# u*B of two of every twelve n: a TensorE product with diagonals of B in place of scaled and turned copies of u

**Profiler page.** One profiled execution on the slowest core, in us unless ns is written; L12 is line 12 of the kernel. 1 busy time (PEld: TensorE's weight loads), 2 busy tenths in 40 slices (PEclk: granted clock), 3 DMA queues, 4 the chain that ended last, 5 costly groups with the idle time before them and its releaser, 6 DMA issues.

```text
span 4290.9 us, 89597 instructions
## 1 busy us (share of the span) xinstructions
PE 3846.1 (90%) x24432; PEld 2878.7 (67%) x24432; DVE 3328.3 (78%) x4406; ACT 3101.5 (72%) x5450; POOL 2878.3 (67%) x2357
## 2 busy tenths in 40 slices
PE   6888899988999899998999889998899989999764
PEld 4665677755777567765678557776587756876521
DVE  6996589974999569985899749996599867997422
ACT  6995499945998369964899449993599737995300
POOL 4995199942999259971799519993399826996100
PEclk9999899989999899998999989998999989999798
DMA  4112044421444224441344304442144413443053
GB/s 138 53 52 64 14 142 156 149 87 52 145 152 135 65 86 153 152 132 38 117 156 149 116 32 136 152 152 77 56 153 152 130 58 107 148 151 121 23 193 138
DMA packets 181985, 480.58 MB, mean 112 GB/s; under 512 B 23056, under 2 KB 25872, under 8 KB 165264
## 3 DMA queue, kind: packets, MB, share of 16 engines
q1 hardware_dynamic: 169360, 435.86, 31.1%
q0 software_dynamic: 12416, 42.21, 2.9%
HBM read 407.67 MB, written 61.93 MB: 109 GB/s over the span
## 4 chain that ended last, share of the span: by engine, by line
PE 61%; issue 12%; ACT 11%; DVE 9%; POOL 5%; ACTq 0%; POOLq 0%; DVEq 0%; DMA 0%
PE ps L562 14%; PE ps L551 12%; PE ps L454 12%; PE ps L471 9%; PE ps L488 5%; ACT v_tok L841 5%; POOL hC L1327 5%; DVE hs L1136 3%; ACT dA L801 3%; PE ps L708 2%; PE ps L463 1%; PE ps L510 1%; PE ps L698 1%; DVE rs L1193 1%; PE ps L621 1%
## 5 line engine op out<-in xcount | busy, mean ns | idle before, releaser
L1327 POOL TENSOR_TENSOR hC<-hs,c_bc 128x512 f32<-128x512 f32 x2048 | 2548.2, 1306 | 158.1 <-DVE hs L1136 149.6
L1136 DVE TENSOR_TENSOR_SCAN hs<-dA,ps 128x512 f32<-128x512 f32 x2048 | 2357.6, 1203 | 91.4 <-PE ps L562 60.0
L841 ACT ACTIVATE v_tok<-x1T,b_tok 128x512 f32<-128x512 f32 x2048 | 1405.3, 711 | 46.9 <-PE ps L562 31.9
L801 ACT ACTIVATE dA<-dtT,a_neg 128x508 f32<-128x508 f32 x2048 | 1417.1, 709 | 12.0 <-DVE hs L1136 7.3
L562 PE MATMUL ps<-ident,v_tok 128*128 128x128 f32 x8192 | 1248.9, 275 | 84.2 <-DVE hs L1136 66.2
L562 PEld LDWEIGHTS ps<-ident,v_tok 128*128 128x128 f32 x8192 | 971.0, 141 | 503.9 <-issue 253.7
L551 PE MATMUL ps<-ident,hC 128*128 128x128 f32 x8192 | 1246.2, 275 | 47.9 <-POOL hC L1327 14.5
L551 PEld LDWEIGHTS ps<-ident,hC 128*128 128x128 f32 x8192 | 944.2, 140 | 121.4 <-POOL hC L1327 116.1
L471 PE MATMUL ps<-w_gu,x2T 128*128 128x512 f32 x1216 | 632.4, 621 | 12.9 <-DVE x2T L1035 12.1
L1343 POOL TENSOR_TENSOR v_tok<-alibi,negm 128x2048 f32<-128x2048 f32 x32 | 144.4, 4514 | 414.3 <-DVE hs L1190 343.2
L488 PE MATMUL ps<-w_down,hT 128*128 128x512 f32 x608 | 308.8, 601 | 13.2 <-ACT hT L779 13.2
(11 more groups left out here) (156 smaller groups left out, 3174.6 us busy)
## 6 DMA issues: line engine op xcount, KB each, us to landing
c_bc<-c_dram SPq DMA_DIRECT2D x512, 256.0 KB, 3.4
w_gu<-in_gu SPq DMA_DIRECT2D x128, 1024.0 KB, 6.9
w_down<-in_down SPq DMA_DIRECT2D x128, 512.0 KB, 3.8
xg<-xs_dram SPq DMA_DIRECT2D x120, 260.0 KB, 3.7
ys_dram<-pbc SPq DMA_DIRECT2D x120, 256.0 KB, 3.4
x_raw<-in_x SPq DMA_DIRECT2D x8, 1024.0 KB, 7.2
dA<-in_ctx SPq DMA_DIRECT2D x8, 1024.0 KB, 5.3
uT<-k_one SPq DMA_DIRECT2D x128, 64.0 KB, 2.0
```

Source lines behind the costliest of these rows:

```text
L801: act_fn(dA[:, c, :, 1:P], dtT[:, c, :].rearrange("p (b t) -> p b t", b=GB)[:, :, 1:P], ACT.Exp, scale=a_neg[:, c, bass.ds(n, 1)]).then_in ...
L841: act_fn(v_tok[:, slot, b, :], u_tok[:, b, :], ACT.Copy, scale=b_tok[:, b, bass.ds(n, 1)]).then_inc(v_act, 1)
L1136: v.tensor_tensor_scan(hs[:, c, :], dA[:, c, :, :].rearrange("p b t -> p (b t)"), bank(4 + (DC * j + c) % 3), 0.0, ALU.mult, ALU.add).then ...
L1327: g_.tensor_tensor(hC[:, c, :], hs[:, c, :], c_bc[:, j % AHEAD, :], ALU.mult).then_inc(hc_done, 1)
```

**Timings so far.**

| | before |
|---|---|
| median of 3 runs | 4294.9 us |
| the profiled execution | 4292.6 us, span 4290.9 us |
| TensorE matmul busy | 3846.1 us (90%) |
| VectorE busy | 3328.3 us (78%) |
| ScalarE busy | 3101.5 us (72%) |
| GpSimd busy | 2878.3 us (67%) |
| scaling of u, ScalarE, 128x512, x2048 | 1405.3 us busy, mean 711 ns |
| exponent for dA, ScalarE, 128x508, x2048 | 1417.1 us busy, mean 709 ns |
| softmax exponent, ScalarE, 128x128, x256 | 76.5 us busy, mean 387 ns |
| turning of the scaled u, TensorE, x8192 | 1248.9 us busy, mean 275 ns |
| turning of the products with C, TensorE, x8192 | 1246.2 us busy, mean 275 ns |

**Computes.**

```python
xn    = (x - mu) / sqrt(var + 1e-5) * norm_w + norm_b
proj  = xn @ x_proj_w.T
delta, B_ssm, C_ssm = split(proj, [128, 128 + 64])
delta = softplus(delta @ dt_proj_w.T + dt_proj_b)
A     = -exp(A_log)
# for every step t, with h of shape (batch, d, n):
dA = exp(dt[:, :, None] * A)
h  = dA * h + dt[:, :, None] * b[:, None, :] * xt[:, :, None]
y  = einsum('bdn,bn->bd', h, c)
```

**Modification.** For j = 2 and j = 8 of each round of twelve, ScalarE scales only the 128x128 identity by B_n, for each of the four sequences, and so writes a matrix with B_n on its diagonal. TensorE multiplies u, in blocks of 128 tokens by 128 channels, by that matrix, in place of turning a scaled copy. The result, u B_n with channels on the partitions, is in the same PSUM bank. The head and the other ten n of a round are as before.

```diff
+BY_DIAG = (2, 8)
...
                 for b in range(GB):
                     if c == 0:
                         pe.wait_ge(v_act, GB * (i * NS + n) + b + 1)
-                    r = nc.tensor.transpose(bank(k_bank)[:, b * P:(b + 1) * P],
-                                            v_tok[:, j % 2, b, c * P:(c + 1) * P], ident[:, :])
+                    if j - HN in BY_DIAG:
+                        r = mm(bank(k_bank)[:, b * P:(b + 1) * P], u_tok[:, b, c * P:(c + 1) * P],
+                               v_tok[:, j % 2, b, 0:P], start=True, stop=True)
+                    else:
+                        r = nc.tensor.transpose(bank(k_bank)[:, b * P:(b + 1) * P],
+                                                v_tok[:, j % 2, b, c * P:(c + 1) * P], ident[:, :])
                 r.then_inc(ub_ready, 1)
...
-            def scale_u(i, n, slot, b):
+            def scale_u(i, n, slot, b, diag=False):
 
                 if b == 0:
                     act.wait_ge(ub_ready, DC * (i * NS + n) + 4)
-                act_fn(v_tok[:, slot, b, :], u_tok[:, b, :], ACT.Copy,
+                act_fn(v_tok[:, slot, b, 0:P] if diag else v_tok[:, slot, b, :], ident[:, :] if diag else u_tok[:, b, :], ACT.Copy,
                        scale=b_tok[:, b, bass.ds(n, 1)]).then_inc(v_act, 1)
 
-            def scan_slot(i, n, j, c, last):
+            def scan_slot(i, n, j, c, last, diag=False):
 
                 exps(i, n, c)
                 if not last:
                     for b in ((), (0, 1), (2,), (3,))[c]:
-                        scale_u(i, n + 1, (j + 1) % 2, b)
+                        scale_u(i, n + 1, (j + 1) % 2, b, diag)
...
-                        scan_slot(i, HN + r * RN + j, j, c, last and j == RN - 1)
+                        scan_slot(i, HN + r * RN + j, j, c, last and j == RN - 1, j + 1 in BY_DIAG)
```

**After the run.** The kernel now needs 2.2% more time.

The kernel went from a median of 4292.85 us to 4385.14 us (4381.36 to 4396.19, 4 runs each): a ratio of 1.0216, with a 95% interval of 1.0188 to 1.0244. It is 92 us slower. The profiled execution has a span of 4384.7 us.

A forecast was written before the change was run, and what follows sets the result against it. Bound by 35 scan rounds with expert tiles, four engines nearly even: TensorE's 60.3 + 4.0 = 64.3 us per round against 62.2 gives 73 us, 140 at most; with a little added, 4375 us, between 4330 and 4420.

The forecast's parts named there:

- TensorE's extra instructions: Scan stage: each float32 product is two TensorE instructions, adding 4.0 us per round, so TensorE needs 64.3 us against 62.2 now.
- V's projection: Source of the product's price: its 16 products of 128x128x128 are 32 instructions in 3.73 us, 0.233 us each.
- ScalarE's relief: Scan stage: eight narrower writes save ScalarE some 2.4 us per round, a gain not on the path once TensorE leads.
- 1.9 us of TensorE's idle time per round: Scan rounds: idle time taken up by added work; if some stays through waits for PSUM banks, loss reaches 140 us at most.
- a little: Allowance on top of the 73 us over 35 rounds, for idle time that stays while TensorE waits for scans.
- four engines are nearly even: Scan rounds of 62.2 us: TensorE works 60.3, ScalarE 61.2, VectorE 59.9, GpSimd 59.7.
- The strongest way to the other side: TensorE catches up, ScalarE sets the pace; round falls towards 59.9 us, kernel about 4230 us; chance of over 0.5% faster 0.07.
- The first group, without tiles: The group without expert tiles has room on TensorE and is held by GpSimd, so it hardly moves.

**Why the prediction was right.**

The forecast was 4375 us, between 4330 and 4420, with TensorE's extra instructions as the reason. Measured were 4385.1 us, 92 us or 2.2% over the kernel before.

The main cause is shown. A float32 product of 128x128 by 128x128 is two instructions on TensorE, and a transpose of the same size is one: four products take 0.89 us, four transposes 0.44. With the products alone, and ScalarE's scaling at full width as before, the kernel took 4388.6 us; with the narrow writes alone and transposes it took 4290.6 us beside 4294.6 of the kernel before. Making each transpose twice, with no product at all, lengthened the scans of all groups by 89.7 us, against 94.6 in the change. (These three kernels leave u B_n out for the two n.) The Trainium skill, in "Perfetto Trace Analysis", section "Transposes", asks that logical transposes be done as transposes and not as standard matmuls; the trace agrees, with the factor of two above. "FP8 and Floating Point Precision", section "TensorE Precision Notes" of the Trainium skill, counts four passes of the array for true float32. The trace fits that, by an estimate: at 2.4 GHz, the level of a granted clock of 1.00, 0.223 us for a product of 128 columns are 4.2 cycles per column, and 0.109 us for a float32 transpose are 2.0. So against a transpose the product costs twice, not four times, and that measured ratio is the one to use for this exchange.

Point by point:

- That a product is two instructions and costs about 2.0 us more per diagonal n, 4.0 per round, was read from V's projection (32 instructions in 3.73 us, so 0.233 us for a product). The direction was right and the size a little high: 0.45 us for each of four blocks, so 1.8 us and 3.6 per round. The 3.73 us run to the end of the last record, 0.27 us long, which overlaps with what comes next: the group behind it starts 3.57 us after the first (2431.52 against 2427.95), 0.223 us for a product, as in the scans of the kernel after:

```profile
2427.95 3.73 PE L454 MATMUL ps<-w_v,dtT 128*128 128x128 f32 x32
2431.52 1.91 PE L463 MATMUL ps<-ident,x1p 128*128 128x128 f32 x16
```

- That ScalarE's relief would be off the path was right, and already so before TensorE got its new work: with the narrow writes alone a round stayed at 62.55 us. Its size, forecast as 2.4 us per round, measured about 2 by ScalarE's busy time (256.0 to 247.6 us in 260 us). The forecast set two unlike numbers against each other: 0.30 us of busy time for a 128x128 write, from the softmax, and 0.60 for the mean of all ScalarE instructions, where a scaling of u has 1405.3/2048 = 0.69. As the relief entered no sum, this didn't matter.
- That some 1.9 us of TensorE's idle time per round would be nearly used up, so that a round grows by 2.1 us and a little, was the weak step. The round grew by 2.70 us, so the kernel absorbed 3.6 - 2.7 = 0.9 us. TensorE is still idle 260 - 255.1 = 4.9 us in 260 us of the scan, 1.2 us per round; 4.8 of the 4.9 us are waits for a scan, which frees one of the three PSUM banks that the turning needs. The forecast had the cost 0.4 us too high and the absorption 1.0 too high. These offset each other in part and leave 0.6 us per round, 21 us of the 94.5, and the 9 us that were added as "a little", without a sum, took up some of that. That the total came within 10 us is in part luck: the forecast asked how much idle time there was and not where it lay, and the same sum for diagonals at j = 2 and 10 would be 4375 us too, where 4343.4 were measured.
- That four engines are nearly even described the kernel before, but left open which sets the pace. The traces show VectorE and TensorE close together: scans some 1.13 us apart with tile work between them, and one wait for TensorE of about 0.5 us behind each four expert products, while 82% of the chain of waits is TensorE. How much a faster VectorE or a lighter TensorE would bring wasn't run. ScalarE had the most busy time, 256.0 of 260 us, and its relief changed no round.
- The strongest way to the other side, that ScalarE sets the pace and the products fall where TensorE can catch up, fell twice. With the relief alone all scans took 2642.7 us against 2642.6. And where TensorE has room is where it builds up its lead over the scans: with a diagonal at j = 8 alone, ahead of the four expert products of j = 9, a round lost 1.82 us; at j = 2 alone, behind those of j = 1, it lost 0.88. Before, VectorE waited once, at the end of j = 9; after, it waits at every scan from the second of j = 9 on, at a spacing of 1.74 us, which is 0.44 + 0.44 + 0.86 us of TensorE work per slot.
- The first group, without tiles, was forecast hardly to move, held by GpSimd: 313.4 us of scans before, 313.2 after.

With both diagonals behind the expert products, at j = 2 and 10, the kernel took 4343.4 us, 50 over the 4293.05 of the kernel before beside it. By the scans, which the clock of other stages doesn't touch, it lost 56.8 us against 94.6 with them at j = 2 and 8: the place is about 38 us of the loss, and the other 57 are what the products cost behind the expert products.

**What to carry to other kernels.**

Price an exchange between engines in instructions of the engine that takes the work: here a float32 product of 128x128 cost two of TensorE's where a transpose cost one, so the exchange pays only where TensorE has real room, and saves nothing if the engine that is relieved only looked the busiest. To find the engine that sets the pace, look at the spacing of its instructions and at its waits, not at busy time alone; ScalarE, at 98%, was relieved of about 2 us in 62.55 for nothing. Light time of an in-order engine ahead of its heavy stretch is where it builds up the lead that hides that stretch, so try added work behind the heavy stretch first. In this kernel the same work cost 0.88 us per round at j = 2 and 0.78 more when j = 10 was added, both behind, and 1.82 at j = 8, ahead; other places weren't tried.

**What the runs showed of the hardware.**

- The mean spacing of the scans is the same to 0.01 us at every j in the kernel before and in the one with the narrow writes alone, though single rounds of one kernel differ by up to 0.56 us. So effects can be read from one trace that medians of runs leave in a few microseconds. Effects of places added up at j = 2 and 8 (0.88 + 1.82 = 2.70 us), and nearly at j = 2 and 10 (1.66 for 1.76).
- TensorE kept the higher of its two clock levels, 2.4 GHz, on transposes alone. In the first group of the kernel before, without tiles, it made nothing but 128x128 transposes through 260 us, 1681 records of them, and the granted clock was 1.00. The Trainium skill, in "TensorE: Matmul & The Clock Gate", section "Part 4: PE-mode transpose", says that the full clock doesn't engage for transposes; this trace shows it granted with them. The stretch, and all the groups that TensorE has in it:

```profile
100.00:360.00 260.00, 230.21 (x1681) 179.94 (x1682) 256.49 (x212) 260.00 (x424) 260.00 (x212) 1.00 0.17 54
```

```profile
L551 PE MATMUL ps<-ident,hC 128*128 128x128 f32 x841 | 138.2, 287 | 29.9 <-POOL hC L1327 2.9
L562 PE MATMUL ps<-ident,v_tok 128*128 128x128 f32 x840 | 126.2, 273 | 0.0
```

- A span can move outside the edited part by more than an effect that one looks for. The tail behind the last scans, the same code in all kernels, has the same 928 TensorE instructions and took 373 us in the kernel after and 386 with the diagonal at j = 8 alone, at granted clocks of 0.86 and 0.83. The view is the stretch of the tail, first after, then j = 8 alone:

```profile
4011.00:4384.00 373.00, 245.50 (x928) 131.93 (x926) 128.02 (x291) 57.77 (x144) 50.13 (x49) 0.86 0.34 118
```

```profile
3986.00:4372.00 386.00, 258.16 (x928) 137.73 (x926) 128.08 (x291) 57.78 (x144) 50.15 (x49) 0.83 0.33 114
```

TensorE alone is busier, by 12.7 us for the same instructions; the other engines did the same work in the same time. The stretches between two groups' scans vary too: added up, they are 1217 us before and 1225 with j = 8 alone. Tail and gaps make up the 18 us that its span has more outside the scans (1666.3 against 1648.3 us), with 2 to 3 us won back ahead of the first scan. The doubled transposes are alike: 17 us more outside the scans, a tail of 383 us, gaps of 1226. The medians of these two kernels stand 10 and 22 us above what their scans add. Part of it may be chance of the execution: the narrow writes alone had a tail of 386 us in an execution of 4303.1 us, while the median of that kernel is 4290.6. Whether the code also shifts the odds wasn't settled, and neither was what makes the clock fall more often in one execution than in the other.
